# Attention scores on four 64x64 tiles, cross values multiplied by their output weights once, and recurrent transposes as 64-column matmuls

## The diff under test

The four parts are these. The scores' contraction of 128 rows is cut into two of 64, so that four 64x64 tiles of the array take each their own rows and half of the moving columns; the mask is made the same way, and the block-diagonal key buffer has half the width. The values of the four condition tokens are multiplied once, for all rows and heads, by the output weights and their product with the gate's (64 x 64 x 512 values, 8.4 MB), in eight units that go by a staging buffer to HBM; each chunk reads its 1 MB back, and the turned cross probabilities multiply it directly, in place of one matmul with the values and a second one with the weights. The two turns of hidden states are matmuls with the identity, each on two tiles of 64 columns. Layer 1's turn stands behind layer 2's, on TensorE and in the order of VectorE.

```diff
-        vcs_rep = carve(PAIRS, D)
-        vcs_bd = carve(PAIRS, D)
+        vw = carve(PAIRS, 2 * D)
         v_bd = carve(CB, H // 2, 2, DH)
         e = carve(2 * 512)
         pT = carve(2 * PAIRS, P)
-        contexts = carve(2 * KT, CN)
-        ctxT, csxT = contexts[:, 0:KT], contexts[:, KT:2 * KT]
...
+        ctxT = carve(KT, CN)
         cs_e = carve(H, NK)
-        cs_pT = carve(P)
+        cs_pT = carve(PAIRS, P)
...
-        k_bd = carve(KT, HG, CN)
+        k_bd = carve(KT, HG // 2, CN)
...
+        vw_dram = nc.dram_tensor("vw_dram", (H * NK, B, 2 * D), F32, kind="Internal").ap()
...
-                pe.transpose(psum[:, 4, 0:P], h1n, ident).then_inc(h1t_ps, 1)
+                for c in range(2):
+                    x = mm(psum[64 * c:64 * c + 64, 4, 0:P], h1n[:, 64 * c:64 * c + 64], ident, start=True, stop=True)
+                x.then_inc(h1t_ps, 1)
...
-                pe.transpose(psum[:, 5, 0:P], h2n, ident).then_inc(h2t_ps, 1)
+                for c in range(2):
+                    x = mm(psum[64 * c:64 * c + 64, 5, 0:P], h2n[:, 64 * c:64 * c + 64], ident, start=True, stop=True)
+                x.then_inc(h2t_ps, 1)
...
-                if before(t, T - 1):
-                    turn_h1(t + 1)
                 if before(t, T):
                     l2_ifg(r, 1, x2s[r], wx2)
                     l2_o(r, 1, x2s[r], wx2)
                 if since(t, 1):
                     turn_h2(t - 1)
+                if before(t, T - 1):
+                    turn_h1(t + 1)
                 if before(t, T - 2):
...
             def step(t, r):
                 if since(t, 1):
                     cell(t - 1)
+                    hidden(t - 1, 1 - r)
                 if before(t, T - 1):
                     copy_h1(t + 1)
                 if since(t, 1):
-                    hidden(t - 1, 1 - r)
+                    layer2_out(t - 1, 1 - r)
...
-            def load_vcs(c):
+            def store_vw(u):
+                m, g, odd = u // 4, u // 2 % 2, u % 2
+                for e in range(2):
+                    sp.wait_ge(vw_done[e], 2 * (u + 1))
+                dst = vw_dram.rearrange("(g r o j) (m b) n -> m g o j b r n", g=KT, r=4, o=2, m=2)[m, g, odd]
+                for j in range(NK):
+                    sp.dma_start(dst[j], vw_stage[32 * j:32 * j + 32, 1 - u % 2]).then_inc(st_vw[u % 2], 16)
+
+            def load_vw(c):
                 apart(sp)
-                src = vcs_dram.rearrange("j (i s) n -> s j i n", s=2)[:, :, bass.ds(c * PAIRS, PAIRS), :]
+                src = vw_dram.rearrange("q (i s) n -> s q i n", s=2)[:, :, bass.ds(c * PAIRS, PAIRS), :]
                 for half in range(2):
-                    for j in range(NK):
-                        sp.dma_start(vcs_rep[64 * half + j:64 * half + 64:NK],
-                                     src[half, j].unsqueeze(0).broadcast_to([H, PAIRS, D])).then_inc(ld_vcs, 16)
+                    sp.dma_start(vw[64 * half:64 * half + 64], src[half]).then_inc(ld_vw, 16)
...
-            sp.wait_ge(vcs_done, NK)
-            sp.dma_start(vcs_dram.rearrange("j b n -> b j n"), vcs_nat).then_inc(st_vcs, 16)
-            sp.wait_ge(st_vcs, 16)
-            load_vcs(0)
             load_zt(1)
             for dst, dram in loads:
                 load(ld_w, dst, dram)
+            for u in range(8):
+                store_vw(u)
+                if u == 3:
+                    for r in range(2):
+                        sp.wait_ge(st_vw[r], 128)
+                    load_vw(0)
+            for r in range(2):
+                sp.wait_ge(st_vw[r], 256)
...
+                if q is not None and c is not None:
+                    sp.wait_ge(a_ps, PAIRS * (q + 1))
+                    load_vw(c)
                 if n is not None:
-                    sp.wait_ge(vcsbd_done, n)
-                    load_vcs(n)
                     spread_k(n)
...
-                for j in range(NK):
+                for g in range(KT):
                     for k in range(KT):
-                        x = mm(psum[0:B, 4 + j // 2, (j % 2) * D:(j % 2 + 1) * D], gtT[:, j, k, :], wvcs[:, k, :],
+                        x = mm(psum[:, 4, g * 256:(g + 1) * 256], wvcs[:, k, g * P:(g + 1) * P], gtT[:, :, k, :],
                                start=k == 0, stop=k == 1)
                 x.then_inc(vcs_ps, 1)
...
+            def fold_values(u):
+                m, g, odd = u // 4, u // 2 % 2, u % 2
+                if u == 0:
+                    pe.wait_ge(pe_w, 2)
+                    pe.wait_ge(cst_done, 2)
+                for e in range(2):
+                    pe.wait_ge(vw_done[e], 2 * u)
+                for r in range(4):
+                    rows = slice(32 * r, 32 * r + 32)
+                    x = mm(psum[:, 4 + r, :], vcsT[rows, odd, g, m, :], w_cs[rows, g, :], start=True, stop=True)
+                x.then_inc(vw_ps, 1)
...
+                apart(pe)
+                for r in range(2):
+                    rows = slice(64 * r, 64 * r + 64)
+                    for half in range(2):
+                        mm(s_ps[half * 64:half * 64 + 64, r, :], mask_l[rows],
+                           mask_r[rows].unsqueeze(1).broadcast_to([T, HG, T]), start=True, stop=False)
                 for g in range(KT):
-                    for half in range(2):
-                        mm(s_ps[half * 64:half * 64 + 64, g, :], mask_l[:],
-                           mask_r[:].unsqueeze(1).broadcast_to([P, HG, T]), start=True, stop=False)
-                    for half in range(2):
-                        b = 2 * p + half
-                        x = mm(s_ps[half * 64:half * 64 + 64, g, :], qT[:, g, b * T:(b + 1) * T],
-                               k_bd[:, g, :, b * T:(b + 1) * T], start=False, stop=True)
+                    for r in range(2):
+                        rows = slice(64 * r, 64 * r + 64)
+                        for half in range(2):
+                            b = 2 * p + half
+                            mm(s_ps[half * 64:half * 64 + 64, r, g * 256:(g + 1) * 256],
+                               qT[rows, g, b * T:(b + 1) * T],
+                               k_bd[rows, g, :, b * T:(b + 1) * T], start=False, stop=g == 1)
...
-                    pe.wait_ge(vcsbd_done, c + 1)
                 pe.wait_ge(pt0_done, PAIRS * c + p + 1)
                 pe.wait_ge(pt1_done, PAIRS * c + p + 1)
                 pe.wait_ge(ctx_done, PAIRS * c + p)
                 for g in range(KT):
                     for half in range(2):
                         for j in range(4):
-                            mm(ctx_ps[32 * j:32 * j + 32, g, half * 64:half * 64 + 64],
+                            x = mm(ctx_ps[32 * j:32 * j + 32, g, half * 64:half * 64 + 64],
                                v_bd[:, 2 * p + half, 4 * g + j].rearrange("p h e -> p (h e)"),
-                               pT[:, 4 * g + j, half * 64:half * 64 + 64], start=True, stop=True)
-                pe.wait_ge(cspt_done, 2 * (PAIRS * c + p + 1))
-                for g in range(KT):
-                    x = mm(csx_ps[:, g, :], vcs_bd[:, p, g * P:(g + 1) * P], cs_pT[:], start=True, stop=True)
+                               pT[:, 4 * (j // 2) + 2 * g + j % 2, half * 64:half * 64 + 64], start=True, stop=True)
                 x.then_inc(pv_ps, 1)
...
+                    pe.wait_ge(cspt_done, 2 * PAIRS * (q + 1))
+                    pe.wait_ge(ld_vw, 32 * (q + 1))
                     pe.wait_ge(v0_done, 4 * nq)
                     pe.wait_ge(v1_done, 4 * nq)
                 if i == 1:
...
                 t = slice(i * P, (i + 1) * P)
                 for k in range(KT):
                     mm(psum[:, bank, 0:D], ctxT[:, k, t], w_is[:, k, 0:D], start=k == 0, stop=k == 1)
-                for k in range(KT):
-                    mm(psum[:, bank, D:2 * D], csxT[:, k, t], w_cs[:, k, 0:D], start=k == 0, stop=k == 1)
+                mm(psum[:, bank, D:2 * D], cs_pT[:, i, :], vw[:, i, 0:D], start=True, stop=True)
                 for k in range(KT):
                     mm(psum[:, bank + 1, 0:D], ctxT[:, k, t], w_is[:, k, D:2 * D], start=k == 0, stop=False)
-                for k in range(KT):
-                    x = mm(psum[:, bank + 1, 0:D], csxT[:, k, t], w_cs[:, k, D:2 * D], start=False, stop=k == 1)
+                x = mm(psum[:, bank + 1, 0:D], cs_pT[:, i, :], vw[:, i, D:2 * D], start=False, stop=True)
                 x.then_inc(a_ps, 1)
...
+                    if q is None and p > 0:
+                        fold_values(2 * p - 2)
...
-                        keys(n, None)
-                    if q is None and p == 2:
-                        pe.wait_ge(row_done, 2)
-                        queries(n, None)
-                    if q is None and p == 3:
-                        values(n)
...
+                    if q is None and p > 0:
+                        if p == 1:
+                            pe.wait_ge(row_done, 2)
+                        fold_values(2 * p - 1)
                     if n is not None and q is not None and p == 3:
```

(98 more changed lines are left out.)

## The computation

```python
# x: (64, 64, 256) f32, cond: (64, 256); H = 16 heads of DH = 16, K = 4 condition tokens
def layer0(z, g):
    q, k, v = heads(z @ Wq + bq), heads(z @ Wk_is + bk_is), heads(z @ Wv_is + bv_is)
    is_ctx = merge(softmax(causal(q @ k.T) * scale) @ v) @ Wo_is + bo_is
    tokens = (g @ Wg + bg).reshape(B, K, D)
    k_cs, v_cs = heads(tokens @ Wk_cs + bk_cs), heads(tokens @ Wv_cs + bv_cs)
    cs_ctx = merge(softmax(q @ k_cs.T * scale) @ v_cs) @ Wo_cs + bo_cs
    gate = sigmoid(concat(is_ctx, cs_ctx) @ Wgate + bgate)
    x = ln(z + gate * cs_ctx + (1 - gate) * is_ctx)
    x = ln(x + gelu(x @ W1 + b1) @ W2 + b2)
    return x @ Wout + bout
def layer1(x, h):        # 64 steps: h = tanh(h @ Wh + x_t @ Wx + b)
def layer2(x, h):        # 64 steps of an LSTM of width 256, h from cond, c from 0
def layer3(x, cond):     # causal convolution of cond, projections, an elementwise scan, Wo
x = x + layer0(x, cond); x = x + layer1(x, cond); x = x + layer2(x, cond); x = x + layer3(x, cond)
```

## Where the time went without the edit

| what | value |
|---|---|
| median of three runs | 1137.56 us |
| the profiled execution, and its span | 1137.11 us, 1135.3 us |
| TensorE busy over the span | 1067.4 us (94%) |
| VectorE, ScalarE, GpSimd busy | 585.7, 378.3, 191.6 us |
| layer 0's first scores, second chunk's first scores | at 33.79 us, at 91.04 us |
| fastest slice of the span by DMA | 187 GB/s |
| layer 3's 64x64 matmuls (L567) in 1010 to 1060 us | 192 records, 3.3 us busy, 220 ns each |
| the two transposes of a recurrent step (L503, L509) | 329 ns each |

### Its profile

The page is one execution under the profiler, slowest core; times in us unless marked ns, Lnnn a source line. Parts: engine busy times, 40 slices in busy tenths (PEclk is TensorE's granted clock), DMA queues, the critical chain, the costliest instruction groups (busy, mean ns, idle before and its releaser), DMA issues. The chain is left out here.

```text
span 1135.3 us, 22006 instructions
## 1 busy us (share of the span) xinstructions
PE 1067.4 (94%) x7926; PEld 682.7 (60%) x7926; DVE 585.7 (52%) x1393; ACT 378.3 (33%) x927; POOL 191.6 (17%) x255
## 2 busy tenths in 40 slices
PE   7878999999999999999999897899999999998688
PEld 4546476666675774765666654556565656564545
DVE  2457558568476576485684622343433343433465
ACT  1122421422423324214224110334444443433444
POOL 2103213014023032130140220111111111110000
PEclk9889899999999999999999998999999999999889
DMA  6502011120021021111100042800000000000013
GB/s 187 167 14 81 1 20 38 38 56 23 14 55 37 0 55 37 18 37 37 37 25 14 1 139 41 127 12 14 12 14 12 14 12 14 12 14 12 2 38 112
DMA packets 68279, 45.18 MB, mean 40 GB/s; under 512 B 40720, under 2 KB 61072, under 8 KB 68240
## 3 DMA queue, kind: packets, MB, share of 16 engines
q1 hardware_dynamic: 68240, 44.65, 15.7%
HBM read 31.65 MB, written 4.59 MB: 32 GB/s over the span
## 5 line engine op out<-in xcount | busy, mean ns | idle before, releaser
L474 PE MATMUL psum<-arena 128*64 128x384 f32 x1024 | 202.5, 493 | 3.8 <-DVE arena L649 3.1
L1162 PE MATMUL psum<-arena 128*128 128x512 f32 x256 | 117.7, 606 | 0.9 <-DVE arena L1392 0.9
L1173 PE MATMUL psum<-arena 128*128 128x256 f32 x512 | 114.8, 380 | 0.0
L480 PEld LDWEIGHTS psum<-arena 128*64 128x64 f32 x1024 | 68.2, 134 | 70.0 <-issue 70.0
L1173 PEld LDWEIGHTS psum<-arena 128*128 128x128 f32 x512 | 96.2, 190 | 16.2 <-issue 3.8
L1503 ACT ACTIVATE arena<-arena 128x1024 f32<-128x1024 f32 x32 | 33.8, 1057 | 184.5 <-DVE arena L1345 184.5
L480 PE MATMUL psum<-arena 128*64 128x128 f32 x1024 | 88.2, 271 | 0.0
L1162 PEld LDWEIGHTS psum<-arena 128*128 128x128 f32 x256 | 47.7, 193 | 58.9 <-issue 55.4
L474 PEld LDWEIGHTS psum<-arena 128*64 128x64 f32 x1024 | 59.5, 134 | 37.7 <-issue 26.6
L785 ACT ACTIVATE arena<-psum 128x256 f32<-128x256 f32 x64 | 24.6, 384 | 169.9 <-PE psum L474 169.9
L1338 DVE TENSOR_REDUCE arena<-psum 128x16 f32<-128x1024 f32 x32 | 39.1, 1223 | 78.2 <-PE psum L1089 78.2
(11 more groups left out here) (165 smaller groups left out, 1930.1 us busy)
## 6 DMA issues: line engine op xcount, KB each, us to landing
arena<-in_xT SPq DMA_DIRECT2D x16, 512.0 KB, 3.6
arena<-arena SPq DMA_DIRECT2D x64, 64.0 KB, 2.4
arena<-vcs_dram SPq DMA_DIRECT2D x64, 64.0 KB, 2.3
arena<-in_x_nat SPq DMA_DIRECT2D x8, 512.0 KB, 4.8
arena<-taps_dram SPq DMA_DIRECT2D x2, 2048.0 KB, 19.8
arena<-arena SPq DMA_DIRECT2D x128, 32.0 KB, 2.9
out<-arena SPq DMA_DIRECT2D x16, 256.0 KB, 2.2
arena<-in_L_cond_W SPq DMA_DIRECT2D x2, 1024.0 KB, 7.6
```

The costliest lines, as they stand in the source:

```text
L474: x = mm(psum[64 * h:64 * h + 64, 2 + r, 0:3 * P], src[:, k, :], w[:, k, 0:3, h * P:(h + 1) * P], start=False, stop=w is wh2 and k == 1, s ...
L480: x = mm(psum[64 * h:64 * h + 64, 6 + r, 0:P], src[:, k, :], w[:, k, 3, h * P:(h + 1) * P], start=False, stop=w is wh2 and k == 1, skip_gr ...
L1162: x = mm(psum[:, 4 + i % 4, :], w1[:, k, i * P:(i + 1) * P], ffT[:, k, :], start=k == 0, stop=k == 1)
L1173: x = mm(psum[:, 4 + i, 0:D], hT[:, k, i * P:(i + 1) * P], w2[:, k, :], start=k == 0, stop=k == FT - 1)
```

## A guess before measuring

TensorE was taken to bound attention and recurrence, so columns it no longer streams come off the span: 1137.6 - 63 - 4 - 24 + 26 = 1073 us, range 1050 to 1100.

## Measured

The kernel now needs 3.3% less time.

The changed kernel took 1101.0 us (median of four runs, 1097.56 to 1101.94) beside 1138.82 us for the kernel before on the same chip (median of four): a ratio of 0.9666, 95% interval 0.9627 to 0.9705. The span of the profiled execution fell from 1135.3 to 1098.5 us. It is faster, by 37.8 us where 64.6 were forecast, and 1.0 us outside the range.

The account below looks back on a forecast made before the run.

Parts of the forecast that it names:

- 67 us saved in layer 0's chunks: Layer 0's attention: 9 us saved in each of seven steps, 63 us, and 4 us at the two ends.
- 24 in the recurrence: Recurrence: two plain turns a step in place of transposes save 0.38 us times 63, or 24 us.
- 26 paid at the front: Start: folded values and displaced second-chunk work push that chunk's scores from 91 to about 117 us, 26 us added.
- some 10 were forecast: Attention: 1.1 us from scores, 0.6 cross-value matmuls, 0.86 projections; 2.55 us a pair, some 10 us a step.
- about three deep or more: Attention scores: four 64x64 tiles overlap, as the tail's 192 matmuls, 220 ns each in 3.3 us, were taken to show.
- 9 us for each of layer 0's seven steps: Layer 0's steady steps: some 10 us less TensorE work, counted as 9 us after the layer norm's lost cover.
- has room: VectorE was taken to have spare time: busy 51.7 of 80 us in attention and 95.9 of 240 in the recurrence.
- loses about 1.5 us of cover: Layer norm's chain ahead of the first turn: about 1.5 us less TensorE work would run beside it.
- 45 us: Start: writing 8.4 MB of folded values to HBM at 187 GB/s, the best slice, takes 45 us beside chunk 0.
- each plain turn should save 0.2 us, two per step: Recurrence: a 0.33 us transpose becomes four f32 passes of about 0.22 us; with the drain, 0.2 us saved a turn.

## Review

### Why the prediction was wrong

The forecast was 1073 us, by 67 us saved in layer 0's chunks, 24 in the recurrence and 26 paid at the front. Measured were 1101.0 us: in the profiled executions 36.8 us were saved in layer 0's steady part and 22.8 in the recurrence, 19.8 were paid at the front, and 3.0 were lost in layer 3.

**TensorE's saving in layer 0 was right as work.** Scores on four 64x64 tiles took 1.20 us a pair in place of 2.17, the cross-value matmuls of 0.6 us went, and a pair's projections fell from 3.45 to 2.59 us: 4 times (0.97 + 0.6 + 0.86), or 9.7 us a step, where some 10 were forecast. One reading on the way was off: 192 small matmuls of layer 3, 220 ns each in 3.3 us, were called about three deep or more, and by these numbers they are 13 deep.

**The step that failed: 9 us for each of layer 0's seven steps, counted on the ground that VectorE "has room" and that the layer norm's chain "loses about 1.5 us of cover".** That chain is VectorE's work ahead of the first turn, and its cover is the TensorE work that runs beside it. The steady steps and their tail gave 36.8 us, not 67. This is the main cause of the miss: part of the saved time became a wait for VectorE's chain, and TensorE, after it had stood idle, ran at a clock of 0.50 to 0.63; the forecast had no term for VectorE's arrears or for the clock. One step by the two traces: 9.7 us of work saved; the wait ahead of the turn 0.63 to 3.21 us, 2.6 lost; another 0.2 us wait ahead of the output projection; the turn, that projection and the first feed-forward matmuls 12.78 us (205.37 to 218.15) in place of 10.36 (195.33 to 205.69), 2.4 lost; 4.5 are left. That step was 4.0 us shorter, and five steps were 4.5 us shorter on the mean. The cover of 1.5 us was sized right (0.6 us of cross values and about 0.9 of scores no longer stand there). Two things were not seen:

- VectorE itself has no time left in that stretch. From the values' copies to the norm's variances (257.79 to 277.85) it is busy 19.23 of 20.06 us, and it added the last bias 1.5 us after TensorE had let it go. The forecast had read its room off the mean of a stretch, 51.7 of 80 us. The same stretch of the kernel before (248.87 to 271.81) shows it busy 19.61 of 22.94 us, so 3.3 us of room, where TensorE was to lose about 6 us: of four pairs' projections, two pairs' scores and one pair's cross values. With the sums and the normalisation of 15 of 16 heads left out in each chunk's first pair, the wait fell from 3.21 to 2.18 us and the kernel to 1086.29 us. VectorE then waited for TensorE again, so about 1.0 us of the 2.6 was its arrears and the rest the lost cover.
- The wait has a price behind it. After 3.2 us without a matmul the granted clock was 0.50 over 5.5 us in one step and 0.63 over 4.7 us in the next, where 0.50 is the lower of its two levels (1.2 and 2.4 GHz); after 0.63 us, before, it was 1.00. With seven idle matmuls, 3.0 us a step, put into the wait, the clock stayed at 1.00 and the kernel took 1089.2 us, 11.8 us less than with the wait empty; 11.3 us of it show in layer 0's steady part. The Trainium skill, TensorE: Matmul & The Clock Gate, section "What's actually happening", says that the throttled state is the default and that activity releases it; the lower clock behind the empty wait and the full clock behind the filled one agree.

So of the 30.2 us that layer 0 fell short, the filled wait gave back 11.3, the price of the clock. Of the other 19 or so, the traces put about 13 down to TensorE's waits for VectorE, an estimate: they grew by 2.8 us a step, where the forecast had charged about 1. The last 6 are not resolved, and no run took that wait away whole. The price at the front, forecast 6 us too high, hid some of the shortfall by luck.

**The price at the front was right in kind and over-sized.** 26 us were forecast, 19.8 measured. The first chunk's pairs end even earlier, at 88.2 us in place of 91.0. Behind them stand the last two units of folded values (88.58 to 96.20, 7.6 us) and the second chunk's keys, queries and values, which had been free cover in the first chunk's pairs (96.20 to 109.87, 13.7 us). The keys alone took 6.6 us in place of 3.6, at a granted clock of 0.53 where it had been 1.00. The forecast had the writes to HBM as the pace, 45 us. They ran from 53.40 to 100.35 us, 47 us, but for the most part beside other work: VectorE's trace shows one wait of 2.8 us for them, ahead of the seventh unit's copy, and the order of TensorE's work sets the rest. This was read from the traces; no run moved the keys, queries and values back or took the writes away.

**The recurrence was right in size, but its working named only half of the cause.** 24 us were forecast, 22.8 measured; a step fell from 5.18 to 4.77 us, 0.41, where 0.38 were forecast. But "each plain turn should save 0.2 us, two per step" holds for both turns only with the new order. With the two turns made plain and layer 1's turn left at its old place a step took 4.98 us and the recurrence got 9.7 us shorter, some of its gain spent on a clock of 0.91 in its first 55 us, where the kernel before had 0.97; the kernel took 1128.33 us. Layer 1's turn saved its 0.20 us there, and layer 2's 0.02: the copy of layer 2's state came too late for the matmuls behind it. Layer 1's turn, moved behind layer 2's, covers that copy, and with it come the other 0.21 us a step. What a plain turn saves is seen next to it too: four matmuls ahead of a 128-column transpose took 0.31 us, and 0.21 to 0.22 ahead of a plain turn. The Trainium skill, TensorEngine Tiling (Array Packing), section "Key Properties", says that a change of the tiling mode drains the engine; the 0.1 us is in line with that.

The remaining 3.0 us were lost in layer 3, which the change doesn't touch; its clock in 25 us of it was 0.75 where a like stretch of 22 us had 0.86 before. Of two more runs with the whole change in them, the one with idle matmuls in layer 0 had 91.4 us in layer 3, the one with VectorE's chain shortened 94.2. So this is not put down to the change, and its cause stays open.

### What to carry to other kernels

When an engine that is full loses work, look up each of its short waits before, and ask for that stretch alone how much idle time the engine that ends that wait has left. Here a wait of 0.63 us was the sign that the two were level, and of 9.7 us saved a step 2.8 became waiting. Where a TensorE wait grows, read the granted clock behind it, and price that too. Work moved into the start-up phase here displaced work that had been free cover there, and most of the bill was that displaced work.

### What the runs showed of the hardware that was not expected

- Idle time of 2.18 us ahead of the turn was followed by a granted clock of 0.76 over the next 4 us, 3.21 us by 0.50 in one step and about 0.63 in the next, 0.63 us by 1.00. In the step shown the lower clock cost 2.4 us behind a wait that grew by 2.6.
- Idle matmuls whose result is thrown away made the kernel faster by 11.8 us, for 24 us of added TensorE work (8 times 3.0).
- Four 64x64 tiles ran the score matmuls, 16 records of 64x256, in 0.97 us (61.63 to 62.60); the eight records of 128x512 on two column tiles that they replace took two times 0.86 us: 1.77 times as long, of a full factor of two in columns.
